# Last ten steps reordered and the lead-in rebuilt in a fused attention and mixture-of-experts block

### What is the reference?

```python
xn = layernorm(x)                                        # (1024, 256)
q, k, v = split(xn @ W_pack)                             # 16, 8, 8 heads of 128
q, k = rope(q), conv2(rope(k), conv_k); v = conv2(v, conv_v)
p = softmax(where((j <= i) & (i - j < 128), q @ k.T / sqrt(128), lowest))
attn = (p @ v) @ W_o
probs = softmax(xn @ router_w); gates = best four, divided by their sum
h1 = silu(xn @ w1[e]); h2 = silu(h1 @ w2[e]); out_e = h2 @ w3[e]     # e = 0..7
return x + attn + sum_e gates[:, e] * out_e
```

### What does the change do?

It has two parts. In the last ten steps, pieces of `TAIL` move within or between steps; in `alone` steps the low halves of hidden units are formed in another place; the low probabilities of the last two units are formed by DVE instead of POOL. Everywhere, `attend`, `project_out` and the first output tile of a half put their matmuls on hi parts first and wait for the lo part only ahead of the matmuls that read it. In the lead-in, ACT issues four of the loads, SP issues the rest in another order and takes the second expert matrix without waiting; the normalised x lives in other buffers; x is transposed tile by tile; warm-up matmuls are split in two groups around the first transposes; ACT splits x ahead of the first expert matrix; the second half of x is normalised, transposed and split in step 2; the Newton step of the inverse root has three operations instead of four; POOL forms both halves of the first two chunks of the second matrix.

```diff
 X_LOADS = 4
-WARM_UP = 22
+WARM_UP = 15
+BRIDGE = 7
...
+            home = rot if t < TILES // 2 else st
+            flat = home[:, :, :].rearrange("p a b -> p (a b)")
+            return flat[:, t % (TILES // 2) * HIDDEN:(t % (TILES // 2) + 1) * HIDDEN]
...
         TAIL = {55: [None, None, ("y", LAST, 0), ("y", LAST, 1)],
-                56: [None, None, ("y", LAST, 2), None],
+                56: [None, None, None, ("y", LAST, 2)],
                 57: [None, None, ("y", LAST, 3), None],
-                58: [None, None, ("h", 2, LAST, 1, 0), None],
+                58: [("h", 2, LAST, 1, 0), None, None, None],
                 59: [None, None, ("h", 2, LAST, 1, 1), None],
                 60: [None, None, ("h", 2, LAST, 1, 2), None],
                 61: [None, None, ("h", 2, LAST, 1, 3), None],
-                62: [None, None, ("y", LAST, 4), None],
-                63: [None, None, ("y", LAST, 5), ("y", LAST, 6)],
+                62: [None, None, ("y", LAST, 4), ("y", LAST, 5)],
+                63: [None, None, ("y", LAST, 6), None],
                 64: [None, None, ("y", LAST, 7), None]}
         FIRST_TAIL = min(TAIL)
+        LAST_PROBS = UNITS - 2
...
+                if kind == "w2" and k < FIRST_W2 and lead_in(g):
+                    continue
...
-            for n in range(X_LOADS):
-                ts = slice(n * TILES // X_LOADS, (n + 1) * TILES // X_LOADS)
-                sp.dma_start(acc[:, ts, :], x_v[:, ts, :]).then_inc(x_in[n], 16)
-            load_group(0)
-            load_expert(w1_raw, w1_v, 0, w1_in)
+            def load_turns(half):
+                toks = slice(half * HALF, (half + 1) * HALF)
+                sp.dma_start(cos_sb[:, toks], cos_t[:, toks]).then_inc(cos_in[half], 16)
+                sp.dma_start(sin_sb[:, toks], sin_t[:, toks]).then_inc(sin_in[half], 16)
+            load_rows(sp, 0)
             sp.dma_start(ident[:, :], ident_c).then_inc(ident_in, 16)
+            sp.dma_start(w1_raw[:, :, :], w1_v[0]).then_inc(w1_in, 16)
+            load_rows(sp, 2)
+            load_rows(sp, 3)
+            load_turns(0)
             sp.dma_start(rw_raw[:, :, :], rw_v).then_inc(rw_in, 16)
-            sp.dma_start(cos_sb[:, :], cos_t).then_inc(const_in, 16)
-            sp.dma_start(sin_sb[:, :], sin_t).then_inc(const_in, 16)
             for n, taps in enumerate((conv_k, conv_v)):
                 flat = taps.rearrange("(a g) c -> a (g c)", a=1)
                 sp.dma_start(conv[:, n * 2 * KV_HEADS:(n + 1) * 2 * KV_HEADS],
-                             flat.to_broadcast([P, 2 * KV_HEADS])).then_inc(const_in, 16)
+                             flat.to_broadcast([P, 2 * KV_HEADS])).then_inc(taps_in, 16)
+            load_expert(w2_raw, w2_v, 0, w2_in)
+            load_turns(1)
...
             load_wo(0)
-            sp.wait_ge(xt_mm, HALVES * KC)
-            load_expert(w2_raw, w2_v, 0, w2_in)
...
             def transpose_x(half):
-                pe.wait_ge(xn_done, (half + 1) * TILES // 2)
-                for k in range(KC):
-                    for t in range(TILES // 2):
+                for t in range(TILES // 2):
+                    pe.wait_ge(xn_done, half * TILES // 2 + t + 1)
+                    for k in range(KC):
                         last = nc.tensor.transpose(xt_ps[half * KC + k][:, t * P:(t + 1) * P],
                                                    xn(half * TILES // 2 + t)[:, k * P:(k + 1) * P], ident[:, :])
-                    last.then_inc(xt_mm, 1)
+                        if t == TILES // 2 - 1:
+                            last.then_inc(xt_mm, 1)
...
+                    if p == 0 and n % 3 == 0:
+                        pe.wait_ge(xlo_done, k + 1)
...
-                wait(pe, ptlo_done, u + 1)
+                wait(pe, pthi_done, u + 1)
                 wait(pe, vlo_done, 2 * g + i * P // HALF + 1)
                 wait(pe, olo_done, u)
-                terms = [(a, b, kt) for kt in ((0, 1) if i else (1,))
-                         for a, b in ((v_hi, pt_hi), (v_hi, pt_lo), (v_lo, pt_hi))]
+                tiles = (0, 1) if i else (1,)
+                terms = [(a, pt_hi, kt) for kt in tiles for a in (v_hi, v_lo)] + [(v_hi, pt_lo, kt) for kt in tiles]
                 for n, (a, b, kt) in enumerate(terms):
+                    if n == 2 * len(tiles):
+                        wait(pe, ptlo_done, u + 1)
...
-                wait(pe, olo_done, u + 1)
+                wait(pe, ohi_done, u + 1)
                 wait(pe, acc_done, u)
-                terms = [(a, b, h) for h in range(GROUP)
-                         for a, b in ((ot_hi, wo_hi), (ot_hi, wo_lo), (ot_lo, wo_hi))]
+                terms = [(ot_hi, b, h) for h in range(GROUP) for b in (wo_hi, wo_lo)]
+                terms += [(ot_lo, wo_hi, h) for h in range(GROUP)]
                 for n, (a, b, h) in enumerate(terms):
+                    if n == 2 * GROUP:
+                        wait(pe, olo_done, u + 1)
...
+                    if layer == 1 and c == 0 and half == 0:
+                        wait(pe, w1lo_done, KC * e + k + 1)
...
+                if t == 0:
+                    terms = [(h2_hi, b, k) for k in range(IC) for b in (w3_hi, w3_lo)]
+                    terms += [(h2_lo, w3_hi, k) for k in range(IC)]
+                else:
+                    terms = [(a, b, k) for k in range(IC) for a, b in ((h2_hi, w3_hi), (h2_hi, w3_lo), (h2_lo, w3_hi))]
                 for n, (a, b, k) in enumerate(terms):
-                    if t == 0 and n % 3 == 0:
+                    if t == 0 and n < 2 * IC and n % 2 == 0:
+                        wait(pe, hhi_done, 2 * quarter_no + IC + k + 1)
...
-                if lead_in(g) and i == 1:
+                if lead_in(g) and i == 2:
                     transpose_x(1)
...
+            keep_warm(WARM_UP)
             pe.wait_ge(ident_in, 16)
             transpose_x(0)
+            keep_warm(BRIDGE)
             steps(pe, step)
...
+                load_rows(act, 1)
+                act.dma_start(wa_raw[:, :, slot_cols(K_SLOT)], k0).then_inc(first_key_in, 16)
+                act.dma_start(wa_raw[:, :, Q0_SLOT * P:V_SLOT * P], q0).then_inc(wa_in, 16)
+                act.dma_start(wa_raw[:, :, slot_cols(V_SLOT)], v0).then_inc(wa_in, 16)
+            load_first()
             deviations(0)
             high_weights("wa", 0, K_SLOT)
+            high_x(0)
             for k in range(KC):
                 high_weights("w1", 0, k)
-            high_x(0)
-            deviations(1)
             act.wait_ge(zeroed, 3)
-            nc.scalar.activation(spare[:, :], k_raw[:, 0:1], ACT.Exp)
             for slot in (Q0_SLOT, Q1_SLOT, V_SLOT):
                 high_weights("wa", 0, slot)
-            high_x(1)
...
+                    deviations(1)
+                    nc.scalar.activation(spare[:, :], k_raw[:, 0:1], ACT.Exp)
...
+                    high_x(1)
...
-                link(nc.vector.tensor_tensor(dev[:, ts], newton[:, ts], rstd[:, ts], ALU.mult))
-                link(nc.vector.tensor_tensor(dev[:, ts], dev[:, ts], rstd[:, ts], ALU.mult))
-                link(nc.vector.tensor_scalar(dev[:, ts], dev[:, ts], -0.5, 1.5, ALU.mult, ALU.add))
-                link(nc.vector.tensor_tensor(rstd[:, ts], rstd[:, ts], dev[:, ts], ALU.mult))
+                link(nc.vector.scalar_tensor_tensor(dev[:, ts], mv[:, ts, 1], LN_EPS, rstd[:, ts], ALU.add, ALU.mult))
+                link(nc.vector.scalar_tensor_tensor(dev[:, ts], dev[:, ts], -0.5, rstd[:, ts], ALU.mult, ALU.mult))
+                link(nc.vector.scalar_tensor_tensor(rstd[:, ts], dev[:, ts], 1.5, rstd[:, ts], ALU.add, ALU.mult))
...
+            low_x(0)
             moments(1)
             variances(1)
-            low_x(0)
-            normalise(1)
...
+                if alone(*step_before(g, i)):
+                    for unit in deferred(g, i):
+                        low_unit(unit)
+                if lead_in(g) and i == 2:
+                    normalise(1)
...
+                ga, ia, ua = unit_at(g, i, -1)
+                if unit_exists(ua) and ua >= LAST_PROBS:
+                    low_probs(ia, ua)
                 if unit_exists(u1):
                     low_out(i1, u1)
-                for unit in deferred(g, i):
-                    low_unit(unit)
+                if not alone(*step_before(g, i)):
+                    for unit in deferred(g, i):
+                        low_unit(unit)
...
+                    low_x(1)
...
-                piece(3)
+                if not alone(g, i):
+                    piece(3)
...
+                if alone(g, i):
+                    piece(3)
...
+            def first_weights(k):
+                pool.wait_ge(w2_in, 16)
+                nc.gpsimd.tensor_copy(w2_hi[:, k, :], w2_raw[:, k, :]).then_inc(w2first_done, 1)
+                pool.wait_ge(w2first_done, k + 1)
+                nc.gpsimd.tensor_tensor(w2_lo[:, k, :], w2_raw[:, k, :], w2_hi[:, k, :].bitcast(F32),
+                                        ALU.subtract).then_inc(w2lo_done, 1)
```

(87 more changed lines are left out.)

3 lines of the change are left out of this document (removed).

### Where does the old version spend its time?

One profiled execution on the slowest core, in us unless ns is written; L12 is line 12 of the kernel. 1 busy time (PEld: TensorE's weight loads), 2 busy tenths in 40 slices (PEclk: granted clock), 3 DMA queues, 4 the chain that ended last, 5 costly groups with the idle time before them and its releaser, 6 DMA issues.

```text
span 645.0 us, 11220 instructions
## 1 busy us (share of the span) xinstructions
PE 623.3 (97%) x3704; PEld 548.6 (85%) x3704; DVE 480.6 (75%) x906; ACT 419.5 (65%) x956; POOL 477.2 (74%) x396
## 2 busy tenths in 40 slices
PE   6889999999999999999999999999999999999786
PEld 6567888898988989898898989889898988988776
DVE  6658677875887778786778758877787867887774
ACT  4656676766767666767767667676667677675640
POOL 2495869867897878868698678978778786976641
PEclk8899999999999999999999999999999999999999
DMA  8311011102011021100121020110211000000000
GB/s 268 131 67 34 34 49 67 34 1 67 17 66 34 2 77 37 69 2 34 50 66 33 1 67 17 67 33 2 74 37 71 1 2 18 1 1 1 9 26 33
DMA packets 23192, 27.31 MB, mean 42 GB/s; under 512 B 1888, under 2 KB 16736, under 8 KB 23136
## 3 DMA queue, kind: packets, MB, share of 16 engines
q1 hardware_dynamic: 23136, 26.60, 12.2%
HBM read 25.55 MB, written 1.05 MB: 41 GB/s over the span
## 4 chain that ended last, share of the span: by engine, by line
PE 82%; DVE 7%; issue 4%; ACT 4%; POOL 1%; DMA 1%; SPq 1%; POOLq 0%; DVEq 0%; ACTq 0%
PE h_ps L599 13%; PE h_ps L601 12%; PE h_ps L600 12%; PE part_ps L509 12%; PE wo_ps L572 6%; PE y_ps L627 6%; PE o_ps L559 6%; PE h_ps L627 6%; PE s_ps L524 2%; PE s_ps L523 2%; PE s_ps L522 2%; PE pt_ps L546 2%; DMA w_raw<-in_L_ffn_w 1%; PE pt_ps L533 1%; POOL w_lo L1206 1%
## 5 line engine op out<-in xcount | busy, mean ns | idle before, releaser
L1102 DVE SCALAR_TENSOR_TENSOR unit_sb<-unit_sb,h_ps 128x512 f32<-128x512 f32 x128 | 87.5, 684 | 95.2 <-ACT unit_sb L815 95.1
L1253 POOL TENSOR_TENSOR h_lo<-unit_sb,h_hi 128x512 fp32r<-128x512 f32 x64 | 87.1, 1361 | 46.1 <-ACT h_hi L822 46.1
L822 ACT CAST h_hi<-unit_sb 128x512 fp32r<-128x512 f32 x128 | 79.7, 623 | 61.1 <-DVE unit_sb L1102 59.6
L1245 POOL TENSOR_TENSOR pt_lo<-pt,pt_hi 128x512 fp32r<-128x512 f32 (+1 forms) x64 | 81.9, 1280 | 30.3 <-ACT pt_hi L794 30.3
L599 PE MATMUL h_ps<-h_hi,w_hi 128*128 128x512 f32 x256 | 101.3, 396 | 2.6 <-POOL w_lo L1206 2.6
L786 ACT ACTIVATE st<-st,low 128x128 f32<-128x128 f32 x128 | 50.4, 396 | 77.9 <-DVE low L1033 77.9
L601 PE MATMUL h_ps<-h_hi,w_lo 128*128 128x512 f32 x256 | 100.2, 391 | 0.0
L600 PE MATMUL h_ps<-h_lo,w_hi 128*128 128x512 f32 x256 | 100.2, 391 | 0.0
L815 ACT ACTIVATE unit_sb<-h_ps 128x512 f32<-128x512 f32 x128 | 76.1, 595 | 31.6 <-PE h_ps L601 30.2
L1206 POOL TENSOR_TENSOR w_lo<-w_raw,w_hi 128x512 fp32r<-128x512 f32 x64 | 95.7, 1510 | 1.3 <-ACT w_hi L705 0.8
L1221 POOL TENSOR_TENSOR rot_sin<-swapped,sin_sb 128x512 f32<-128x512 f32 x48 | 62.8, 1308 | 36.1 <-ACT swapped L752 36.1
(11 more groups left out here) (146 smaller groups left out, 1898.1 us busy)
## 6 DMA issues: line engine op xcount, KB each, us to landing
w_raw<-in_L_ffn_w SPq DMA_DIRECT2D x16, 512.0 KB, 3.3
w_raw<-in_L_ffn_w SPq DMA_DIRECT2D x8, 1024.0 KB, 5.0
wa_raw<-in_L_attn_W_pack SPq DMA_DIRECT2D x16, 128.0 KB, 2.5
wa_raw<-in_L_attn_W_pack SPq DMA_DIRECT2D x8, 256.0 KB, 2.7
wo_raw<-in_L_attn_W_o SPq DMA_DIRECT2D x8, 256.0 KB, 2.6
acc<-in_L_attn_hidden SPq DMA_DIRECT2D x4, 256.0 KB, 4.5
out<-acc SPq DMA_DIRECT2D x8, 128.0 KB, 1.7
cos_sb<-in_cos SPq DMA_DIRECT2D x1, 512.0 KB, 6.0
```

The source lines that it names most:

```text
L822: nc.scalar.copy(halves_of(layer)[0][:, c, :], unit_sb[:, c % 2, :]).then_inc(hhi_done, 1)
L1102: nc.vector.scalar_tensor_tensor(unit_sb[:, c % 2, :], unit_sb[:, c % 2, :], 1.0, h_ps[c % 2][:, :], ALU.add, ALU.mult).then_inc(silu_done, 1)
L1245: nc.gpsimd.tensor_tensor(pt_lo[:, cols], pt[:, cols], pt_hi[:, cols].bitcast(F32), ALU.subtract).then_inc(ptlo_done, 1)
L1253: nc.gpsimd.tensor_tensor(lo[:, c, :], unit_sb[:, c % 2, :], hi[:, c, :].bitcast(F32), ALU.subtract).then_inc(hlo_done[0], 1)
```

### What were the times without the change?

| what | value |
|---|---|
| median of three runs | 647.12 us (645.65 to 648.17) |
| the profiled execution's own time | 647.13 us |
| its span in the trace | 645.0 us |
| PE busy | 623.3 us (97%) |
| DVE busy | 480.6 us (75%) |
| POOL busy | 477.2 us (74%) |
| ACT busy | 419.5 us (65%) |
| mean bandwidth of the transfers | 42 GB/s |
| first matmul that is not a warm-up or a transpose | at 13.84 us |
| first layer-2 chunk of expert 0 ends | at 37.8 us |
| last add into the result begins | at 642.13 us |

### What did the forecast say?

PE was taken as busy 479.80 of 480 us between 100 and 580 us, so only the two ends could gain: 647.1 - 6.0 (lead-in) - 5.5 (tail) = 635.6 us, from 631 to 641 us in 8 of 10 cases.

### Did it help?

Run time went down by 0.78%.

The changed kernel takes 641.16 us (median of six runs, 640.26 to 642.15), the one before 646.49 us in the same comparison (six runs, 644.71 to 648.17). The ratio is 0.9922 with a 95% interval of 0.9906 to 0.9938, so the change gains 5.0 us (4.0 to 6.1): 0.78% faster, less than half of the 11.5 us forecast, and 641.16 us lies just above the forecast range of 631 to 641 us. The profiled execution took 642.15 us with a span of 640.1 us; before it was 645.0 us.

The account below looks back on a forecast made before the run.

Parts of the forecast that it names:

- the steady part: Between 100 and 580 us: PE is busy 479.80 of 480 us, so waiting less for lo parts gains nothing.
- The identity loaded early: Lead-in: PE waits 2.4 us for the identity, loaded behind the weights; the new queue brings it right after the first rows.
- Full clock between 10 and 20 us: Lead-in: transposes and seven bridging matmuls fill PE's idle hole, lifting the clock from 0.66 to full speed, worth 2.3 us.
- The second matrix split before PE asks: Lead-in: early load and POOL's two casts split the second expert matrix before PE needs it, removing a 2.6 us wait.
- 1.3 us taken off for DVE: Lead-in: deduction from 7.3 us, as DVE must still do x's second half in step 2 and the gates; leaves 6.0 us.
- Two thirds of 8.0 us of waits kept in the tail: Tail: of 8.0 us of PE waits, 5.5 us gained; the serial last chain and waits that only shift take the rest.
- The layer-2 chunk ahead of the value transposes: Tail: the layer-2 chunk moved ahead of the value transposes covers a PE wait of 2.1 us.
- DVE forms the last low probabilities: Tail: DVE forms the last low probabilities, listed among the measures against the 8.0 us of waits; no size of its own.
- The way to the other side: Both ends: clock stays 0.66 (+3.4 us), POOL's casts cancel the early load, DVE hands back the tail; about 650.5 us, chance 0.02.

### Why was the prediction wrong?

The forecast was 635.6 us, 6.0 us from the lead-in and 5.5 us from the last ten steps. The direction, the place of the gain and the steady part (no gain, since PE is busy 474.79 of 475 us there) were right. Both sums were about twice too large: the lead-in gave 2.8 us and the tail 2.3 us.

The main cause of the measured gain is two shifts. The first projection starts 3.0 us earlier (10.84 instead of 13.84 us), and 2.75 us of that are still there at the fourth projection (35.07 instead of 37.82 us). And the last serial chain, from the last transposed probabilities to the last add, fell from 8.57 to 6.23 us. Between the two the kernel takes as long as it did (595.74 us before, 595.88 us now). With the old tail behind the new lead-in the kernel took 643.57 us against 646.75 us before, and its last chain 8.56 us again.

**The identity loaded early: 2.4 us, about the right size, but not by the reason given.** PE no longer waits for the identity, and its first transposes start at 8.14 instead of 11.05 us. But in the kernel before the transposed x would have found ACT occupied: it rounded the first expert matrix, whose load landed at 10.75 us, and took up x only at 11.80 us. By that trace an earlier identity alone would not have moved the first projection. In the changed kernel ACT rounds x first, at 9.38 us, and this new order together with the earlier transposes starts the projections 3.0 us earlier. That is read from the two traces; no run put either of the two back alone.

**Full clock between 10 and 20 us: 2.3 us, not seen in the time.** The granted clock there did rise from 0.66 to 1.00, and PE executed 36 matmuls there instead of 25. But PE was then not the engine that set the pace. It ran its first projection and chunks faster and waited for DVE: 2.1 us for rotated parts, 1.1 us for the second half of x, 1.1 us for the silu. From the first to the fourth projection the kernel takes 24.23 us now and took 23.98 us before. The clock alone was not varied. In the profiled run it then dipped to 0.83 between 20 and 30 us. The dip cost nothing that can be seen: from the second to the fourth projection that run took 18.11 us, and three kernels with the same lead-in and 1.00 in that stretch took 18.02 to 18.17 us.

**The second matrix split before PE asks: 2.6 us, won in one place and mostly lost in another.** From the third to the fourth projection, where this split is waited for, the kernel took 8.03 us and takes 5.57 us, and PE's own wait for it fell from 2.6 to 1.0 us, so the term came nearly in full there. But from the first to the third it took 15.95 us and takes 18.66 us. With POOL's early casts taken out these two stretches were 8.02 and 16.87 us. POOL's added work lies where DVE normalises the second half of x: there the four normalising operations took 2.22 us with the casts and 1.39 us without, and the first silu started at 20.55 us with them and at 18.67 us without, 0.59 us of it because the taps landed earlier in that run. The kernel without the early casts took 642.78 instead of 641.16 us; by the ratios they are worth about 1.1 us, with overlapping intervals. The Trainium skill's page "SBUF — State Buffer", section "Who interferes with whom", states that a DVE instruction with two SBUF inputs contends with a GpSimd instruction that reads SBUF, and that a DVE instruction in a two-port mode and GpSimd lock each other out of one shared pair of ports, so that the one that comes second "fully blocks". The trace agrees: an operation with two SBUF inputs on four elements per partition took 0.16 us alone and 0.62 us beside POOL's rounding, both ending at the same time.

**1.3 us taken off for DVE: far too little, and this is the step that failed in the lead-in.** The sum added up PE's waits and left the chain behind them as it was. That chain runs through DVE and ACT, and it took back what the clock and the second matrix were to give: of 7.3 us on the list 2.75 us arrived at the fourth projection, so 4.5 us were lost and not 1.3. With ACT's wait of 2.5 us for the convolution taps taken away, the copy that ACT makes for the rotary turn came 2.36 us earlier but the fourth projection only 0.56 us, since the second half of x held DVE from 14.91 to 19.97 us. With that half moved ahead of the third step of the lead-in, the second projection waited 4.39 us for DVE's rotation and the kernel took 643.92 us.

**Two thirds of 8.0 us of waits kept in the tail: the step that failed there.** PE's waits fell only from 8.0 to 5.3 us, and the gain was 2.3 us where 5.5 us were forecast. The layer-2 chunk ahead of the value transposes did remove their wait of 2.1 us, but it no longer covers the low half of the values: 1.5 us of new wait. The output tile that went from ahead of the projection to behind it, in the second of the last ten steps, uncovered another 2.1 us; with this entry put back alone, that wait was 0.6 us, all waits together still 5.0 us, and the kernel took 642.04 us. Work that was cover in one place was taken from another. In the profiled run the clock was 0.66 between 590 and 595 us, behind such a wait; with the old tail and the same lead-in the same stretch had 1.00. What this dip costs was not isolated; 0.34 of the 4.23 us of PE's work in that stretch would be 1.4 us, an estimate.

**DVE forms the last low probabilities: counted as a gain, worth nothing that can be measured.** With them back on POOL the kernel took 640.94 us and the last chain 5.99 us. What shortened the chain is mostly that the unfolding of the last probabilities no longer stands on DVE behind an accumulate that waits for PE: 1.84 of its 2.34 us by the trace. How the rest divides between the earlier output tile and the matmuls on hi parts going first was not tried apart.

**The way to the other side** (a low clock for another 10 us, POOL's casts cancelling the earlier load, and the tail handed back) came about in part. The clock between 10 and 20 us did not stay low, but of the 2.6 us expected of the second matrix only about 1.1 us were left over, and of the tail's 5.5 us 2.3 us. The 3.0 us of the earlier start did not depend on these, so the kernel did not become slower.

### What carries over to other kernels?

A list of what the busiest engine waits for is not a sum of gains: each wait hides a chain on other engines, and what shrinks the time is a shorter chain. Find one piece of work that both traces have, ask what chain leads to it, and count only what leaves that chain. Where pieces of work serve as cover for waits, moving one uncovers another wait, so list what stood behind the piece as well as what it will stand in front of. And work given to POOL "for free" can be paid for by DVE when DVE is on the chain in that stretch. When a term of a forecast comes out at its size, look at the chain all the same: here the wait for the identity was not the last thing in the way.

### What did the runs show of the hardware?

- Small DVE operations stretched several times over beside POOL. The same operation on 128x4 took 0.16 us alone, 0.62 us beside POOL's rounding and 1.21 us beside a POOL multiplication (1.31 us); a subtraction on 128x16 took 0.17 us before and 1.12 us with the second half of x put ahead of it. DVE's four normalising operations of 128x256 took 1.38 us with POOL idle, and 2.22 to 2.72 us with POOL busy.
- A load of 8 KB was among the slow ones to land: the taps of the values, issued at 6.19 us, landed 8.7 us later, where the 64 KB of the identity, issued at 1.23 us, took 3.3 us. Before the change the two loads of taps took 5.6 and 5.2 us. So its size did not set its time; what was queued ahead of it and beside it was not tried apart.
- The granted clock fell after short idle times of PE at both ends: 0.83 between 20 and 30 us and 0.66 between 590 and 595 us, with 1.00 around them; such means are mixes of the clock's two levels, 2.4 and 1.2 GHz. The idle times of PE just ahead were 0.9 and 1.1 us at the one place and 2.1 us at the other. But such idle times did not always bring a fall: the kernel with the new lead-in and the old tail had a mean of 1.00 over the whole span, although PE waited longer in its tail (8.3 us in all, up to 2.1 us at once), and two other kernels with idle times of 0.7 and of 1.0 to 1.1 us at the first place kept 1.00 between 20 and 30 us.
